# Half-width diagonal masks and a reordered set-up in a two-layer attention and experts kernel

## The edit

It has three parts. **Masks:** `maskm_w` and `maske_w` go. A wide bank's mask is now a product of 256 columns, from the first two blocks of the narrow mask, and is written only to the diagonal half of each head. **Order of the set-up:** SyncE loads the rows of batch 0 ahead of everything else, and `cnt` behind `wqt`. VectorE fills `vaug`, which was GpSimd's work; GpSimd keeps the fill of `kst` for layer 0. `geo` signals for itself (`geo_made`) and TensorE waits for that alone. The casts `identb` and `minusb` and the query weights (`dve_weights`) come behind VectorE's piece of the first step, and the other casts (`dve_constants`) behind that of the second. TensorE waits for `consts_made` only ahead of the first masks. **ScalarE** runs one small activation of the same function as soon as the constants are in.

```diff
@@ TensorE, wide banks
-                        mask(dst[:, :], maske_w[:, :, :, :].rearrange("p a b q -> p (a b q)"))
+                        mask(dst[:, :].rearrange("p (a w) -> p a w", a=2)[:, :, 0:P], maske_n[:, 0:2, :])
...
-                        mask(dst[:, :], maskm_w[:, :, :, :].rearrange("p a b q -> p (a b q)"))
+                        mask(dst[:, :].rearrange("p (a w) -> p a w", a=2)[:, :, P:T], maskm_n[:, 0:2, :])
...
+                if li == 0 and isinstance(s, int) and s == MAXIMA:
+                    pe.wait_ge("ones_set", 2)
+                    pe.wait_ge("consts_made", 1)
@@ VectorE
+        def dve_weights(dve):
+            nc.vector.tensor_copy(identb[:, :], cst[:, 0, :])
+            nc.vector.tensor_scalar(minusb[:, :], cst[:, 0, :], -1.0, None, ALU.mult)
+            dve.wait_ge("proj_in", 16 * 2)
+            dve.wait_ge("wq_ps", 1)
+            nc.vector.tensor_copy(wqkv[0][:, 0, :], pX[0][:, 0:P])
+            nc.vector.tensor_scalar(wqkv[1][:, 0, :], wqkv[1][:, 0, :], float(LAYERS[1]["hd"]) ** -0.5, None,
+                                    ALU.mult).then_inc(s_("wq_made"), 1)
+
+        def dve_constants():
+            nc.vector.tensor_copy(earlier[:, :], cst[:, 3, :])
+            nc.vector.tensor_copy(run[:, :], first_row)
+            for a in range(4):
+                nc.vector.tensor_copy(maskm_n[:, a, :], cst[:, 1, :])
+                ins = nc.vector.tensor_copy(maske_n[:, a, :], cst[:, 2, :])
+            ins.then_inc(s_("consts_made"), 1)
...
-                            first = isinstance(s, int) and b[1] < FIRST
-                            dve.wait_ge("x_in", 16 if first else 32, apart=True)
+                            part = 1 + (b[1] > 0) + (b[1] >= FIRST) if isinstance(s, int) else 3
+                            dve.wait_ge("x_in", 16 * part)
...
+            def with_setup(s, m, on_):
+                step(s, m, on_)
+                if li == 0 and s == 1:
+                    dve_weights(dve)
+                if li == 0 and s == 2:
+                    dve_constants()
+            attention_steps(dve, li, with_setup)
...
-            for mk in (maskm_w, maske_w):
-                nc.vector.memset(mk[:, :, :, :], 0.0).then_inc(s_("bf_made"), 1)
-            dve.wait_ge("bf_made", 2)
+            nc.vector.memset(vaug[:, :, :, :, :], 0.0).then_inc(s_("vaug_zero"), 1)
+            dve.wait_ge("vaug_zero", 1)
+            hd = LAYERS[0]["hd"]
+            nc.vector.memset(vaug[:, :, :, :, hd:hd + 1], 1.0).then_inc(s_("ones_set"), 1)
             dve.wait_ge("consts_in", 64)
@@ GpSimd, pool_fill
-                .then_inc(s_("filled"), 1)
-            pool.wait_ge("filled", n + 1)
+                .then_inc(s_("filled" if n else "ones_set"), 1)
+            if not n:
+                pool.wait_ge("ones_set", 2)
+                return
@@ SyncE
+            load_x(0, 1)
             nc.sync.dma_start(cst[:, :, :], consts.rearrange("s p c -> p s c")).then_inc(s_("consts_in"), 16)
...
+            nc.sync.dma_start(cnt[:, 0:2 * E + NJ], counts).then_inc(s_("consts_in"), 16)
+            for lo, hi in ((1, FIRST), (FIRST, B)):
+                load_x(lo, hi)
@@ TensorE, ScalarE, GpSimd, start
-            pe.wait_ge("consts_made", 1)
+            pe.wait_ge("geo_made", 1)
...
-            act.wait_ge("ones_set", 1)
+            act.wait_ge("consts_in", 64)
+            nc.scalar.activation(geo_in[:, :], hs[:, :], ACT.Identity)
...
-            pool.wait_ge("consts_made", 1)
+            pool.wait_ge("vaug_zero", 1)
```

More of the change, by code:

```diff
@@ L175, in build @@
         geo = sb("geo", [P, P])
+        geo_in = sb("geo_in", [P, 1])
         wrs = sb("wrs", [P, E])
@@ L264, in s_ @@
             return sems[name]
-        for name in """consts_in x_in proj_in weights_in bf_made consts_made filled wq_ps wq_made ones_set spare_in
+        for name in """consts_in x_in proj_in weights_in consts_made geo_made filled vaug_zero wq_ps wq_made ones_set spare_in
             c_sum c_add c_stats1 c_stats c_eps c_rstd c_bias c_norm c_gam c_bet c_x
@@ L575, in step @@
                     if isinstance(s, int) and s < STACK + RING:
-                        sp.wait_ge("ones_set", 1 + li)
+                        sp.wait_ge("ones_set", 2 + li)
                     at = 0
@@ L1415, in _, with load_x @@
             sp = Waiting(sp, s_)
+            def load_x(lo, hi):
+                nc.sync.dma_start(x[:, lo * QC:hi * QC, :],
+                                  x_in[lo:hi].rearrange("b (c p) d -> p (b c) d", p=P)).then_inc(s_("x_in"), 16)
+            load_x(0, 1)
             nc.sync.dma_start(cst[:, :, :], consts.rearrange("s p c -> p s c")).then_inc(s_("consts_in"), 16)
-            nc.sync.dma_start(cnt[:, 0:2 * E + NJ], counts).then_inc(s_("consts_in"), 16)
             nc.sync.dma_start(hs[:, :], hs_in).then_inc(s_("consts_in"), 16)
             nc.sync.dma_start(wqt[:, :], wq_t).then_inc(s_("consts_in"), 16)
[L1420 to L1423, removed]
+            nc.sync.dma_start(cnt[:, 0:2 * E + NJ], counts).then_inc(s_("consts_in"), 16)
+            for lo, hi in ((1, FIRST), (FIRST, B)):
+                load_x(lo, hi)
+                if lo == 1:
                     nc.sync.dma_start(wqkv[0][:, 1:3, :], w_a.rearrange("p (a c) -> p a c", a=2))\
@@ L1459, in _ @@
             nc.vector.memset(x[:, NT:NT + 1, :], 0.0)
-            for mk in (maskm_w, maske_w):
-                nc.vector.memset(mk[:, :, :, :], 0.0).then_inc(s_("bf_made"), 1)
-            dve.wait_ge("bf_made", 2)
+            nc.vector.memset(vaug[:, :, :, :, :], 0.0).then_inc(s_("vaug_zero"), 1)
+            dve.wait_ge("vaug_zero", 1)
+            hd = LAYERS[0]["hd"]
+            nc.vector.memset(vaug[:, :, :, :, hd:hd + 1], 1.0).then_inc(s_("ones_set"), 1)
             dve.wait_ge("consts_in", 64)
             link(dve, nc.vector.tensor_scalar(geo[:, :], cst[:, 4, :], hs[:, 0:1], None, ALU.mult))
[L1467 to L1480, removed]
-            ins.then_inc(s_("consts_made"), 1)
-            dve.wait_ge("proj_in", 16 * 2)
-            dve.wait_ge("wq_ps", 1)
-            nc.vector.tensor_copy(wqkv[0][:, 0, :], pX[0][:, 0:P])
-            nc.vector.tensor_scalar(wqkv[1][:, 0, :], wqkv[1][:, 0, :], float(LAYERS[1]["hd"]) ** -0.5, None,
-                                    ALU.mult).then_inc(s_("wq_made"), 1)
+            nc.vector.scalar_tensor_tensor(out=geo[:, :], in0=cst[:, 0, :],
+                                           scalar=float(LAYERS[0]["hd"]) ** -0.5, in1=geo[:, :],
+                                           op0=ALU.mult, op1=ALU.add).then_inc(s_("geo_made"), 1)
             for li in range(2):
```

13 lines of the change are left out of this document (4 added, 9 removed).

## The computation

```python
x = L0_attn_a_x                                   # (16, 256, 128) float32
x = x + attn_a(layernorm(x))                      # 8 heads of 16, causal, with a geometric term
x = x + ffn(layernorm(x))                         # 8 experts, 128 -> 512 -> 128, top 2 of 8 per token
x = x + attn_b(layernorm(x))                      # 16 heads of 8, not causal
x = x + ffn(layernorm(x))
...
# attn_a
scores = einsum('bhqd,bhkd->bhqk', q, k) * scale
scores = where(tril(ones((T, T))), scores, -inf)
geo = q_proj[..., :, None] * k_proj[..., None, :] # signed sums of the first 3 components of q and k
scores = scores + head_scales[None, :, None, None] * geo
attn = softmax(scores); out = einsum('bhqk,bhkd->bqhd', attn, v).reshape(B, T, C) @ w_out
```

## Baseline

| | us |
|---|---|
| median of three runs | 1011.74 |
| range of the three | 1009.86 to 1013.29 |
| the profiled execution, time / span | 1008.01 / 1006.2 |
| TensorE busy | 813.6 (81%) |
| VectorE busy | 647.6 (64%) |
| ScalarE busy | 481.9 (48%) |
| GpSimd busy | 434.8 (43%) |
| mean granted TensorE clock | 0.897 |
| attention of layer 0, about | 0 to 250 |
| experts of layer 0, about | 280 to 430 |
| attention of layer 1, about | 440 to 790 |
| experts of layer 1, about | 820 to 965 |

### Profiler output for the unedited kernel

One profiled execution on the slowest core, in us unless ns is written; L12 is line 12 of the kernel. 1 busy time (PEld: TensorE's weight loads), 2 busy tenths in 40 slices (PEclk: granted clock), 3 DMA queues, 4 the chain that ended last, 5 costly groups with the idle time before them and its releaser, 6 DMA issues.

```text
span 1006.2 us, 22168 instructions
## 1 busy us (share of the span) xinstructions
PE 813.6 (81%) x6318; PEld 574.9 (57%) x6318; DVE 647.6 (64%) x2334; ACT 481.9 (48%) x1129; POOL 434.8 (43%) x510
## 2 busy tenths in 40 slices
PE   2799999986189999915998999899998359999930
PEld 1355555554179999902554555555554149999920
DVE  3346767665346666645788778887884526666657
ACT  2456666654023333312676566657775213333323
POOL 4002444435735555521335444545232515666643
PEclk9999999999589999955899799989997669999975
DMA  6545554431277888616343444334320167777754
GB/s 181 126 95 118 128 127 126 126 83 44 76 218 229 229 231 234 183 42 169 109 120 93 118 122 120 90 103 124 104 76 23 42 190 228 232 232 230 228 158 129
DMA packets 111618, 141.89 MB, mean 141 GB/s; under 512 B 14896, under 2 KB 90544, under 8 KB 108976
## 3 DMA queue, kind: packets, MB, share of 16 engines
q1 hardware_dynamic: 102208, 121.10, 44.0%
q0 software_dynamic: 9088, 18.89, 5.7%
q10 hardware_dynamic: 256, 1.08, 0.4%
HBM read 102.88 MB, written 36.66 MB: 139 GB/s over the span
## 4 chain that ended last, share of the span: by engine, by line
PE 56%; DVE 16%; issue 11%; DMA 7%; ACT 4%; POOL 3%; SPq 3%; DVEq 0%; POOLq 0%; ACTq 0%
PE attn L1307 14%; PE score L1298 7%; PE max L1298 7%; DVE mx L905 5%; PE max L660 5%; PE attn L693 5%; PE score L636 3%; PE misc L729 3%; PE misc L701 2%; POOL xs L1165 2%; DMA qst<-scr 2%; PE attn L1289 2%; PE misc L759 2%; PE max L608 2%; PE score L608 1%
## 5 line engine op out<-in xcount | busy, mean ns | idle before, releaser
L905 DVE TENSOR_REDUCE mx<-max 128x2 f32<-128x512 f32 x352 | 238.3, 683 | 97.4 <-PE max L660 94.2
L430 ACT ACTIVATE prob<-score 128x512 f32<-128x512 f32 x352 | 204.9, 602 | 125.1 <-PE score L636 122.0
L1390 POOL DMA_INDIRECT ys<-yt,idw x156 | 150.2, 963 | 149.1 <-DVE yt L1361 123.7
L339 POOL TENSOR_TENSOR rstd<-rstd,halfm 128x2 f32<-128x2 f32 (+1 forms) x65 | 51.3, 789 | 312.5 <-DVE rstd L332 312.3
L660 PE MATMUL max<-kst,qst 72*128 72x256 bf16 (+2 forms) x768 | 144.4, 279 | 24.3 <-DVE mx L905 16.8
L1307 PE MATMUL attn<-wsl,prob 128*128 128x128 f32 x1248 | 152.1, 275 | 0.0
L1165 POOL DMA_INDIRECT xs<-row,index x128 | 126.5, 989 | 47.3 <-issue 28.6
L1307 PEld LDWEIGHTS attn<-wsl,prob 128*128 128x128 f32 x1248 | 145.7, 192 | 0.1
L636 PE MATMUL score<-qst,kst 74*128 74x256 bf16 (+2 forms) x768 | 141.3, 274 | 3.0 <-DMA qst<-mparts 2.7
L1326 ACT ACTIVATE prob<-score,wsl 128x256 f32<-128x256 f32 x78 | 37.0, 474 | 218.7 <-PE score L1298 218.7
L693 PE MATMUL attn<-prob,vaug 128*32 128x256 f32 (+1 forms) x1536 | 119.5, 384 | 1.3 <-ACT prob L430 0.6
(11 more groups left out here) (142 smaller groups left out, 1235.9 us busy)
## 6 DMA issues: line engine op xcount, KB each, us to landing
wsl<-in_wall SPq DMA_DIRECT2D x78, 578.0 KB, 4.2
scr<-parts SPq DMA_DIRECT2D x32, 384.0 KB, 2.9
qst<-scr SPq DMA_DIRECT2D x64, 192.0 KB
xt<-xs SPq DMA_DIRECT2D x78, 132.0 KB
kst<-scr SPq DMA_DIRECT2D x16, 576.0 KB
row<-row SPq DMA_DIRECT2D x32, 128.0 KB, 3.5
yg<-ys SPq DMA_DIRECT2D x32, 128.0 KB, 2.8
kst<-scr SPq DMA_DIRECT2D x16, 192.0 KB
```

The source lines that it names most:

```text
L339: nc.gpsimd.tensor_tensor(rstd[:, which, slot, :, 1], rstd[:, which, slot, :, 0], half, ALU.pow)\
L430: nc.scalar.activation(prob[:, g % 2, k, :], pS[(g * NB + k) % 2][:, :], ACT.Exp)\
L905: nc.vector.tensor_reduce(mx[:, sl[4], a:a + 2 * n - 1:2], pM[(g * NB + k) % 2][:, :].rearrange("p (h w) -> p h w", h=n), axis=AX.X, op=AL ...
L1390: nc.gpsimd.indirect_dma_start(out=ys, out_offset=bass.IndirectOffsetOnAxis(ap=idw[:, k, c, 0:1].bitcast(U32), axis=0), in_=yt[:, k, c, :] ...
```

## Timing with the edit

The kernel now needs 1.4% less time.

The kernel after takes 996.56 us in the median of four runs (992.79 to 998.93), the kernel before 1010.80 on the same chips (1008.76 to 1013.29): a ratio of 0.9859, 95% interval 0.9818 to 0.9899. A second, longer comparison (experiment e5) gives 0.9897, interval 0.9855 to 0.9939. The ratios are those on record; they are not the quotients of the medians (0.9909 in e5). Over all comparisons of this study, made on several chips, the kernel before has a median of 1008.5 us in 61 runs, the kernel after 998.0 in 10, so 10.5 us less. The forecast was 12.0 us less, and 1000 us. The profiled execution took 998.86 us with a span of 997.0, against 1008.01 and 1006.2.

What follows compares the result with a forecast made beforehand. TensorE's stream was taken to bound layer 0's attention, VectorE to pace the set-up, scratch DMA also limiting the first 80 us. Savings 6.0 + 3.8 + 2.2 = 12.0 us gave 1000 us, eight-in-ten range 993.5 to 1006.5.

Steps and rivals of the forecast that it cites:

- Set-up: Start of the kernel up to the first scratch write: 6.0 us saved, bounds 5.0 and 6.6.
- Steps (a) to (f): Set-up path from constants to the later casts: first transpose at 9.9 us in place of 16.39, 6.5 us earlier.
- Step (g): First scratch write meets the pads' transfer: half a microsecond of 6.5 lost, 1 to 1.5 if it queues behind their landing.
- Step (d): Set-up, ScalarE: table load starts when the constants are in, at 6.1, over before the bias is ready; 1.28 us saved.
- Step (a): Set-up, constants: one more issue ahead costs some 0.5 us, so `geo` starts at about 6.2 in place of 5.79.
- Masks in the steady steps: Layer 0 attention: three of eight wide masks count, 0.33 us a step, 3.3 us over ten steps.
- only the set-up pays: Rival on the masks: ScalarE or VectorE ends the wait everywhere, 6 us stay, 1005.7 us; chance 0.12.
- all masks pay: Rival on layer 0's masks: all count, 14.1 + 6.0 = 20.1 us saved, 991.6 us; chance 0.08.
- Masks in the ramp: First 80 us: half of the wide masks' share of the chain is saved, 2.2 us, bounds 0.5 and 2.7.
- layer 1 lands worse: Rival in layer 1: a shifted start gives two or three more steps with a clock fall, 1006 us; chance 0.06.
- second rival: Set-up: VectorE's fill held by GpSimd's `kst` fill, or scratch write late; about 4 us lost, 1004 us; chance 0.09.
- The clock in layer 0: Rival: TensorE's added idling makes the clock fall, 2.4 us in each of ten full steps, 1024 us; chance 0.05.

Runs made afterwards that it cites:

- e5: The unchanged kernel after, measured again with more runs against the kernel before: 998.77 us against 1007.93, ratio 0.9897.
- e6: The kernel after with the copy of 924 KB of pads moved behind the attention of layer 0: ratio 0.9903 to the kernel before.
- e9: The kernel after with batch 0 loaded behind the constants, one semaphore per load of rows; one execution, 14th send 0.5 to 0.6 us ahead of the kernel after.
- e2: The set-up alone: the kernel after with full wide masks; 1006.87 us, ratio 0.9971 to the kernel before.
- e7: The kernel after without ScalarE's small early activation; one execution, 14th send 2.1 us before the kernel after.
- e10: The kernel after with the pads moved behind layer 0's attention and no early activation; one execution, first mask at 26.51 us.
- e11: The kernel after with pads behind layer 0's attention and batch 0 behind the constants: 998.87 us, ratio 0.9907 to the kernel before.
- e12: e11 with GpSimd's fill of `kst` split, a third at the start and the rest later: 995.43 us, ratio 0.9902 to the kernel before.
- e3: The kernel after with full masks in the five wide places of a step forecast to count nothing; one execution, steady step 12.47 us.
- e4: The kernel after with full masks in the three wide places of a step forecast to count; one execution, steady step 12.78 us.

## Afterwards

### Why the prediction was right, step by step

**Set-up (forecast 6.0).** Steps (a) to (f) came out within 0.4 us: `geo` at 5.92 (6.2), statistics at 6.45 (6.8), transposes at 9.58 (9.9), scratch write at 16.06 (16.4). Step (g), the meeting with the pads, was there and larger: the write took 0.8 us longer than before, in e5 1.1, and 1.0 to 1.3 longer than in e6, where I took 0.5. Against that the write was issued 6.81 us earlier and not 6.5. The two errors nearly cancel: 6.03 at the first read-back, 5.67 at the first mask. My worst case of 1 to 1.5 us was too small: e9's write took 3.0 us longer than e6's. But the set-up alone is worth 7.05 us by the 14th send (e2), since the ramp added to it; that I had not forecast. Step (d) was right in size and wrong in moment, since the load runs at 0.71; e7 and e10 show that with the pads in the way its 1.28 us had no worth at the first mask. Step (a) named the constants as what `geo` waits for. That was half of it: GpSimd's fill of `kst` would have held it to 6.0 anyway (e11, e12).

**Masks in the steady steps (3.3 of them in ten).** Shown by e3 and e4. From the 4th to the 14th send it is 128.6 us before, 125.2 after, 125.4 in e3 and 128.2 in e4: 3.4 us where 3.3 were forecast, and e3 and e4 lie within 0.04 us a step of the theory. The rivals "only the set-up pays" and "all masks pay" fall with this.

**Masks in the ramp (2.2).** Too large. At the 4th send e2, with full masks, is at 70.33 and the kernel after at 69.05: 1.3 us. In the ramp the place where the clock falls goes with as much as all the masks are worth (e7), and other masks seem to count than in the steady steps (e3, e4), so the fractions of the chain were a poor guide there. Of the 0.5 us for the thin last steps some 0.3 can be seen, in the step behind the 14th send: 11.78 to 11.81 us before, in e2 and in e4, and 11.45 to 11.51 in eight of the ten with half masks in all places. In the steps behind it the gain is lost in the spread.

**Sum.** By the 14th send I had 11.5 us, measured 11.67. That it fits so well is in part luck: the set-up brought 7.05 us by then and not 6.0, the masks 4.6 and not 5.5. Behind it the total varies: 9.2 us in the pair of profiles and in e5's medians, 14.2 in the first medians, 10.5 over all. The rival "layer 1 lands worse" was right in kind and too narrow: the parts between attention and experts vary as much as the steps of layer 1. In its profile e2 is 3.5 us slower than the kernel before in the steps of layer 1 (286.2 against 282.7), and its medians keep 2.6 of the 7.05 us. Its interval speaks against a mere draw; what in a shifted start would make such a course more likely stays open. A slip in the second rival changed nothing: by its own rows a fill held to 9.3 delays `geo` from 6.2 by 3.1 us and not 2.6.

**The clock in layer 0.** TensorE idles in two more places of each step, and the granted clock stayed at 1.00 in every window of 20 us from 60 to 200 us. But "the clock of 80 to 220 us is under 1" was one of my signs of a wrong forecast, and in the profiled execution the window of 200 to 220 has 0.91. It is one fall in the thin last steps, where the stretch with 2.75 of 4 us busy had made me expect none, and the step in which it lies is 1.5 us longer than before. The rival needed five such steps. The rule of the Trainium skill, "TensorE: Matmul & The Clock Gate", section "A second HAM failure mode: psum-queue depth-cycling", that short idle times between groups make the clock swing, did not bite in the steady steps, with TensorE busy 18.30 of 20 us; the fall at 212 us came behind one wait of 1.40 us for a DMA and not behind short ones only.

### What to carry to other kernels

Shortening TensorE's instructions pays only at the places where TensorE ends the wait behind it; follow one steady step around and mark which engine ends each wait, and of the eight masks of a steady step five can be seen to be free before anything is built. This holds for the steady steps; in the ramp e3 and e4 point the other way. When work at the start moves forward, look for the bulk transfer that it now meets, and for a long fill on GpSimd beside the first VectorE operations. Judge an edit of 1% by marks inside the profile ahead of the first part that varies, and the total only over many runs; the two are not the same, as e2 shows with 7.05 us at the mark and 2.6 in the total.

### What the runs showed of the hardware

- A VectorE operation on float32 in SBUF was held until a GpSimd fill ended: `geo` took 1.19 us from 4.81 beside a fill to 5.91 (e11), and 0.29 us at 4.85 beside none (e12); in the kernel before the cast of `identb` took 2.31. VectorE's own fill of `vaug` (2.62 us from 1.71) ran beside the same GpSimd fill. The Trainium skill, "SBUF — State Buffer", section "SBUF: two separate sides", has GpSimd and some VectorE operations lock each other out of a pair of ports; the trace agrees for the operations that read SBUF, and the second rival, a fill that is held, did not come true.
- From the issue of a scratch write of 384 KB to the read-back that waits for it there were 2.6 us where no pads were issued ahead (e6), and 2.8, 3.6, 3.9 and 5.6 us where 924 KB of pads had been issued 3.7, 2.9, 2.5 and 1.2 us ahead of it (e7, the kernel after, e5, e9).
- VectorE's fill took 0.85 ns an element for 3072 elements, less than the 1.05 that I had read from 256.
- A 256-column bf16 product with its own weights goes every 0.11 us at full clock, so three in a row hide three weight loads (137.87 to 138.20).
- ScalarE's table load ran at 0.71, ahead of a wait for a DMA that ended at 5.92, when an activation stood behind that wait, and at 8.48 without it (e7).
